# First layer of a hybrid block: the Newton steps of the fast-weight stage on 32x32 tiles instead of padded 128x128 ones

**Profile.** One profiled execution on the slowest core, in us unless ns is written; L12 is line 12 of the kernel. 1 busy time (PEld: TensorE's weight loads), 2 busy tenths in 40 slices (PEclk: granted clock), 3 DMA queues, 4 the chain that ended last, 5 costly groups with the idle time before them and its releaser, 6 DMA issues. The chain is left out here.

```text
span 1592.6 us, 24218 instructions
## 1 busy us (share of the span) xinstructions
PE 1184.2 (74%) x9146; PEld 797.5 (50%) x9230; DVE 923.1 (58%) x2071; ACT 675.4 (42%) x1176; POOL 598.5 (38%) x652
## 2 busy tenths in 40 slices
PE   3479779689451987247799989798988998528881
PEld 1268568468451987113344445344534443228881
DVE  4548658647462334667667776767675774123334
ACT  3434334333130443023466656555664666313330
POOL 4532532430556523532441045223523203134564
PEclk9679889889755999558899999999999999659996
DMA  7000590300202333111101010101001000222314
GB/s 262 24 5 8 84 84 8 126 4 8 76 32 92 97 107 96 59 26 47 40 10 27 8 34 2 34 21 34 8 11 31 24 18 18 77 80 75 113 64 124
DMA packets 118196, 83.53 MB, mean 52 GB/s; under 512 B 19520, under 2 KB 108736, under 8 KB 117696
## 3 DMA queue, kind: packets, MB, share of 16 engines
q1 hardware_dynamic: 109376, 64.10, 16.7%
q0 software_dynamic: 8704, 17.88, 3.3%
HBM read 35.60 MB, written 41.62 MB: 48 GB/s over the span
## 5 line engine op out<-in xcount | busy, mean ns | idle before, releaser
L2129 DVE TENSOR_REDUCE att_mx<-att_ps 128x1 f32<-128x512 f32 (+3 forms) x608 | 383.2, 660 | 158.3 <-PE att_ps L2008 78.6
L1856 ACT ACTIVATE att_prob<-att_ps 128x1024 f32<-128x1024 f32 (+3 forms) x384 | 297.9, 810 | 231.0 <-PE att_ps L2024 105.2
L2005 PE MATMUL att_ps<-att_kT,att_q1T 128*128 128x512 bf16 (+3 forms) x715 | 218.2, 340 | 44.6 <-DVE att_mx L2129 31.9
L2021 PE MATMUL att_ps<-att_q2T,att_kT 128*128 128x512 bf16 (+3 forms) x737 | 184.1, 328 | 7.0 <-ACT att_prob L1856 2.4
L2005 PEld LDWEIGHTS att_ps<-att_kT,att_q1T 128*128 128x128 bf16 x768 | 72.2, 98 | 213.4 <-DVE att_mx L2129 144.8
L2035 PE MATMUL att_pso<-att_prob,att_v 128*32 128x512 f32 (+3 forms) x1536 | 167.5, 509 | 2.7 <-ACT att_oT L1850 1.9
L1384 DVE TENSOR_TENSOR moe_hid<-moe_gated,moe_ps_u 128x256 f32<-128x256 f32 (+1 forms) x128 | 62.3, 487 | 154.4 <-ACT moe_gated L1159 119.4
L1705 POOL CAST att_qm_rows<-att_nm 128x32 bf16<-128x32 f32 x48 | 15.7, 327 | 319.0 <-DVE att_nm L2138 314.8
L1092 POOL DMA_INDIRECT returned<-moe_ys,moe_to_token x80 | 83.2, 1040 | 59.2 <-ACT moe_ys L1149 37.3
L1084 POOL DMA_INDIRECT slots<-moe_rows,moe_place_i x80 | 77.4, 968 | 67.8 <-DVE moe_place_i L1344 32.7
L2021 PEld LDWEIGHTS att_ps<-att_q2T,att_kT 128*128 128x128 bf16 x768 | 72.8, 99 | 52.4 <-ACT att_prob L1856 12.3
(11 more groups left out here) (355 smaller groups left out, 2534.0 us busy)
## 6 DMA issues: line engine op xcount, KB each, us to landing
slots<-fw_zeros SPq DMA_DIRECT2D x2, 5120.0 KB, 32.5
moe_xs<-slots SPq DMA_DIRECT2D x16, 322.5 KB, 3.0
moe_xs<-slots SPq DMA_DIRECT2D x16, 320.0 KB
returned<-fw_zeros SPq DMA_DIRECT2D x2, 2048.0 KB, 9.2
late_xb<-x SPq DMA_DIRECT2D x8, 512.0 KB, 5.1
att_kT<-att_kT_all SPq DMA_DIRECT2D x64, 64.0 KB
moe_fetched<-returned SPq DMA_DIRECT2D x8, 512.0 KB, 5.4
results<-moe_ys SPq DMA_DIRECT2D x16, 192.0 KB
```

Source lines behind the costliest of these rows:

```text
L1856: nc.scalar.activation(prob[(2 * n + pair) % 4][:, :, 0:size], pair_scores(pair, size), ACT.Exp, scale=SCORE_SCALE).then_inc(exp_done, 1)
L2005: last = nc.tensor.matmul(scores[:, k], q1T[t % 2][:, j * P:(j + 1) * P], kT[t][h + k][:, 512 * c:512 * c + size], start=not masked_at_onc ...
L2021: last = nc.tensor.matmul(scores[:, h], kT[t][2 * pair + h][:, i * P:(i + 1) * P], q2T[t % 2][:, first:first + size], start=not masked_at_ ...
L2129: nc.vector.reduce_max(mx[:, c, j, h:h + g], ps1[unit % 2][:, 0:g * size].rearrange("p (g n) -> p g n", g=g), AX.X).then_inc(max_done, 1)
```

**Old kernel.**

| what | us |
|---|---|
| time, median of 3 runs (1515.34 to 1519.5) | 1518.84 |
| the profiled execution: its span (no other time is given of it) | 1592.6 |
| the first stage in it, to the last output product | 427.4 |
| in chunk 0: backward from 63.7, Newton steps from 101.8 to 170.1, new state at 177.7 | |

**Computes.**

```python
def newton_schulz5(G):
    X = X / (norm(X) + 1e-07)
    for a, b, c in NS_COEFFS:            # five steps
        A = X @ X.T                      # 32x32, X is 32x64
        Bm = b * A + c * (A @ A)
        X = a * X + Bm @ X
def step((W0, W1, W2), (qi, ki, vi, li)):
    o = W1 (silu(W0 qi) * (W2 qi))       # the output of the chunk, with the old weights
    dw0, dw1, dw2 = gradients(W0, W1, W2, ki, vi, li)
    W = renorm(W + newton_schulz5(dw))   # for each of the three
```

**Modification.** The three Newton operands hold no padding any more. `Y` is one buffer [128, 3, 2, 128] with two batches on the two sides. A step has three products over all three gradients at once, each of 48 matmuls of one head: `grams` (64 rows x 32 columns), `quadratics` (32x32, A by B where B = cA + bI, so that A'B is the polynomial), and `new_y` (X by M, 32 rows x 64 columns). X itself is no longer multiplied: `turn_y` transposes Y (6 transposes) into X. Only the last step has `new_w1` for the third gradient. ACT copies A (2 x 192) and half of Y, DVE makes B (2 x 192, `linear`), M (384) and copies the other half of Y. `keep_own`, `add_scaled` and `polynomial` go.

```diff
+            def grams():
+                for g in range(3):
+                    for b in range(BATCH):
+                        for h in range(H):
+                            y = Y[side(b), g, b // 2, DH * h:DH * h + DH]
+                            k = DH * (2 * g + b // 2)
+                            last = nc.tensor.matmul(banks[quadrant((h + b) % H), b % 2, k:k + DH], y, y, start=True, stop=True)
+                last.then_inc(newton_psum, 1)
+            def turn_y():
+                ...
+                        last = nc.tensor.transpose(banks[:, 4 + n, P * j:P * j + P], Y[:, m // 2, m % 2, :], ident[:])
+            def quadratics():
+                ...
+                            at, k = quadrant((h + b) % H), 2 * g + b // 2
+                            last = nc.tensor.matmul(banks[quadrant(h), b, DH * g:DH * g + DH], A[at, b % 2, k], B[at, b % 2, k], start=True, stop=True)
+            def new_y(groups):
+                ...
+                            last = nc.tensor.matmul(banks[side(b), 2 + h, k:k + DH], X[quadrant(h), g, b, :], M[quadrant(h), b, g], start=True, stop=True)
```

```diff
@@ PE, the loop of a chunk
+                pe.wait_ge(dgate_done, c * BATCH + BATCH)
+                turn_rows(c + 1)
                 gradients(c, BATCH - 1)
-                turn_rows(c + 1)
+                pe.wait_ge(xt_done, 2 * (c + 2))
+                project(c + 1, range(4))
                 pe.wait_ge(rs_done, c + 1)
                 nc.tensor.matmul(banks[:, 0, 0:12], block_ones[:], rs[:], start=True, stop=True).then_inc(fro_psum, 1)
+                project(c + 1, range(4, CT))
                 pe.wait_ge(start_done, c + 1)
+                start_y()
                 for it in range(IT):
+                    grams()
                     if it == 0:
+                        pe.wait_ge(raw_done, (c + 2) * CT)
+                        query(c, 0)
+                    else:
+                        turn_y()
+                    pe.wait_ge(a_done, 2 * (step + 1))
+                    pe.wait_ge(bm_done, 2 * step + 1)
+                    quadratics()
...
+                query(c, BATCH - 1)
+                pe.wait_ge(state_added, c + 1)
+                pe.wait_ge(heads_done, c + 2)
+                    turn(c + 1, 2, 2)
+                    turn(c + 1, 1, 4)
+                turn(c + 1, 0, 0)
+                output(c, BATCH - 1)
@@ ACT, the backward loop
+                    normalize(c + 1, range(2 * b, 2 * b + 2))
@@ DVE, between the copy of fro and the steps
-                query_product(c, 0)
+                if c + 2 <= LAST:
+                    statistics(c + 2)
                 dve.wait_ge(root_done, c + 1)
```

More of the change, by code:

```diff
@@ L787, in _ @@
[L787 to L796 removed]
+                        query_product(c, 1)
@@ new lines, in _ @@
+                    if it == 3 and c + 1 < LAST:
+                        rates(c + 1)
+                    if it == 4:
+                        query_product(c, 2)
+                    for e in range(2):
+                        dve.wait_ge(a_done, 2 * step + e + 1)
+                        last = linear(it, e)
+                    last.then_inc(bm_done, 1)
+                    if it == 0:
+                        sums_of_rows(c + 1, 1)
+                    if it == 1:
+                        sums_of_heads(c + 1, 0)
```

307 lines of the change are left out of this document (158 added, 149 removed).

**Forecast.** PE's padded products were taken to bound the Newton steps, a chain of short waits through all engines the rest. Sum -9.7 - 3 x 24 - 3 x 1.9 + 22 + 30 = -35 us, taken to -30: 1489 us, range 1455 to 1519.

**Outcome.** Faster: a run takes 3.3% less time than it did.

The changed kernel takes **1468.2 us** (median of 4, 1465.82 to 1470.05) where the kernel before, timed beside it, takes 1517.81: a ratio of 0.9672, 95% interval 0.9655 to 0.9688, 49.6 us less. The prediction was 1489, 30 us less: the sign and the range hold, and the gain is larger by 20 us.

What follows compares the result with a forecast made beforehand.

Steps and rivals of the forecast that it cites:

- Start, -9.7: Before chunk 0's steps: distribute starts 7.3 us sooner without normalize(1) ahead, and |z| on ACT saves 2.4: -9.7 us.
- Ahead of the steps, -1.9 a chunk: Between gradients and first gram: one query, tanh and product fewer before X is ready, -1.9 us a chunk.
- Rows of chunk 3, +22: In chunk 1, statistics now ahead of X wait for rows loaded behind the slot DMAs: +22 us, once.
- rows there in time: Rival: slot DMAs run faster outside the profiler, so chunk 1 does not wait; -52 us, 1467 us, chance 0.12.
- A step, -24 a chunk at full clock: Newton steps on small tiles: a chunk's five take 44.2 us against 68.3, -24 us a chunk.
- The clock, +8 a chunk and +6 for the turns: PE's clock falls in steps 3 and 4, +8 us a chunk; cold turns behind the steps add 6 in all.
- falls at once: Rival: PE's clock falls at once in each chunk, whose steps take 62 us; -6 us, 1513 us, chance 0.25.
- Issue, 0, "at worst 19": PE's waits for its own instructions, tripled in a step: counted as nothing, 15 x 1.26 = 19 us at worst.
- Cold start of chunk 1, +5: Chunk 1's first step, behind the wait for rows, runs at a cold clock with a slow query: +5 us.
- Row tiles in one PSUM bank: Rival: in the square, products from four row quarters into one bank run one after another; +60 us, 1549 us, chance 0.02.

Runs made afterwards that it cites:

- experiment 1: Changed kernel with the two DMAs that fill the slots moved from the end of chunk 0 to the end of chunk 1: 1466.53 us, 0.9619 of the kernel before.
- experiment 2: Changed kernel with the statistics of chunk c+2 moved back from ahead of X into steps 1 and 3: 1463.34 us, 0.9600 of the kernel before.
- experiment 7: Changed kernel with the DMA of the slots' single values cut in three, one piece behind each chunk: 1460.54 us, 0.9607 of the kernel before.
- experiment 8: Changed kernel with both the slots' zeros and their single values cut in three, pieces behind each chunk: 1452.27 us, 0.9549 of the kernel before.

**Why the prediction was right, and where not.**

Its sum was -35, taken to -30; the stage gave -47.2.

- **Start, -9.7**: right, -10.5, and the first backward product at 53.15 where 54 was said. Putting the normalisation back cost 7.2 us at the first X; no run took the other part, |z| on ACT, by itself.
- **Ahead of the steps, -1.9 a chunk**: the sign is right; -4.9 and -3.1 in the two chunks without the wait.
- **Rows of chunk 3, +22**: right in place and size: 25.3 us of idle time, +21.2 for the stretch, and it is in the timed runs too, since experiments 1, 2, 7 and 8 take parts of it out. The rival "rows there in time", whose 1467 is the time that came out, is false all the same: the right number with the wrong mechanism. What failed is my reading of which DMA holds the queue: the zeros do, and the values behind them then keep the DMA engines busy for some 15 us before the rows land.
- **A step, -24 a chunk at full clock**: this is the term that was mis-sized. Its step "48 cost 3 x 0.45 + 0.22 = 1.6 us" took the rate from 32 records of L437; ninety-six take 1.01 us in the gram and about as much in the square, near the lower bound of 0.9, and 1.17 in the new Y. That is 1.6 us a step, 8 us a chunk: an estimated 36 instead of 44 us for a chain without other losses. The details beside it hold: z blocked for 3 us beside POOL, free in chunk 1; M of step 1 late behind the reduce; B 2.0 us late. The state's square was not blocked (0.96 us), and neither z nor the late M touched all three chunks.
- **The clock, +8 a chunk and +6 for the turns**: it falls, as said, but already in step 0 (0.50 at 96.00, while PE is busy for all of 1.90 us), not from step 3 on, and comes back in between. That is nearer to the rival "falls at once", but its 62 us a chunk did not come: at 0.50 a product takes 1.2 to 1.6 us (L531 1.22 at 209.43, L557 1.61 at 244.23), not 2.7. The turns behind the steps cost nothing: 24.0 against 23.7 us. Rows at 0.50 like 1.97 for 1.10 us (L513) and 1.54 for 0.87 (L539) are there; what they are worth on the path no run separates.
- **Issue, 0, "at worst 19"**: the step that failed. 17.5 us in 19 places, 5.8 a chunk. I had one row, 1.26 us, and asked what releases it only afterwards. The bound of 19, fifteen times that row, came close by luck: the waits stand at borders in the list, not once in each step.
- **Cold start of chunk 1, +5**: not seen; its steps are the shortest, 47.3 us. The borders of its blocks fall better (6 waits, 4.4 us).
- **Row tiles in one PSUM bank**: L548 takes products from four row quarters into one bank at 1.01 to 1.10 us for 96, about as fast as L531 at 1.01, where the rival had 5.6. That rival is gone.

So for a chunk: 44.2 + 8 = 52.2 was said, 49.6 measured: 36 for the chain, 6 of issue, and some 8 that clock and the rest share. Two errors, 8 us one way and 6 the other, nearly cancel: that a chunk's steps came out within 3 us of the forecast is in part luck. Against -30 the difference of 17 is: steps -50.0 against -43 (3 x -16 + 5), turns 6, start and ahead of the steps 4.

**What to carry to other kernels.**

Count instructions, not only work: when a product is split into many small ones, the list grows, and a fast engine waits at the borders of its instruction blocks, above all while a DMA of thousands of single values is being worked off. Look at how far apart issue waits stand (here 127 to 128 matmul records, or multiples). A DMA with a long row in its queue may be held by what was issued ahead of it; cut that in pieces. And look at windows in which the DMA engines are busy but move almost nothing: put such a DMA beside stretches in which nobody waits for rows and the engines need few instructions.

**What the runs showed of the hardware.**

- Ninety-six records of 32-column f32 matmuls (the gram, L531) take 1.01 us at full clock, 10.5 ns each, though a single one lasts 219 ns in the mean of its group.
- PE's issue waits stand 256 instructions or a multiple apart; they took 0.2 to 2.2 us in the changed kernel, and 7.27 and 8.40 us in experiment 1, while the slots' 10240 single values were worked off. 128 instructions that do nothing made the kernel 7 us faster, with intervals that just overlap.
- 10240 values of 4 bytes, 0.04 MB, kept the DMA engines busy for some 15 us: from 187 to 196 us 6908 packets carried 0.03 MB.
- A DMA of 5.2 MB is issued in 0.55 us and then holds up the next one in its queue for 30 us; cut to half it holds it for 12.5.
- From 96.00 to 97.90 PE was busy for all of 1.90 us, with 64-column products, and its granted clock was 0.50; ahead of them it had waited 1.20 us and done 35 records of the new Y.
